# First batch of a two-layer hypergraph convolution: order of ReLUs, w2 splits, beta steps, sums and first aggregations

### Which function is being tuned?

```python
# x [128,128,512], adj [128,128,128]; W1 512->1024, W2 1024->512
def hypergraph_conv(x, adj, W, b):
    H = (adj != 0).astype(x.dtype)
    w = adj.reshape(N, -1)[:, :C]
    xw = jnp.einsum('ncd,hd->nch', x, W)
    Dn = 1 / einsum('nce,ne->nc', H, w)     # 0 where the sum is 0
    Be = 1 / H.sum(axis=1)                  # 0 where the sum is 0
    m = Be[:, :, None] * jnp.einsum('nce,nch->neh', H, xw)
    return Dn[:, :, None] * jnp.einsum('nce,neh->nch', H, m) + b
h = relu(hypergraph_conv(x, adj, W1, b1))
h = layer_norm(h, gamma, beta)
y = hypergraph_conv(h, adj, W2, b2)
out = _layernorm(x + y + x)
```

### Which lines change?

Only the order in the first batch is changed. ScalarE runs the ReLUs of tiles 0 and 1 ahead of the first splits of w2. VectorE makes three of the eight beta steps ahead of its first rl, one at tile 4, and four behind the block sums; the sums of tiles 5 to 7 (and squares 4 to 6) come behind the last rl; residuals and split_sum stand ahead of or behind first_norm in another order. On TensorE the transposes of the next operator move from (0, 3) to (0, 5), the fold from (1, 6) to (1, 3), the beta product from (2, 5) to (2, 2), and the first two aggregations from (3, 2) and (3, 6) to (2, 5) and (3, 3); the pairs are graph and tile of project.

```diff
         block = ctx.enter_context(nc.Block())
+        T_AT, FOLD_AT, BETA_AT, Y_AT, EARLY_BETA = (0, 5), (1, 3), (2, 2), ((2, 5), (3, 3)), 3
+        LATE_ADD = 5
         BE_STEPS, D_STEPS, VAR1_STEPS, SUM_STEPS = 3, 9, 6, HT - 1
         def summed(b, ht):
...
             def between_terms(b, i, ht, first, last_batch):
                 of_batch = pieces(b)
-                if i == 0 and ht == (3 if first else 1) and not last_batch:
+                if (i, ht) == (T_AT if first else (0, 1)) and not last_batch:
                     transpose_operator(b + 1)
-                if (i, ht) == (1, 6 if first else 2):
+                if (i, ht) == (FOLD_AT if first else (1, 2)):
                     statistics(b, last_batch)
-                if (i, ht) == (2, 5) and first:
+                if (i, ht) == BETA_AT and first:
                     weight_beta()
-                if (i, ht) == ((3, 2) if first else (2, 4 if last_batch else 3)):
+                if (i, ht) == (Y_AT[0] if first else (2, 4 if last_batch else 3)):
                     aggregate_y(b, of_batch[0])
-                if (i, ht) == (3, 6) and first:
+                if (i, ht) == Y_AT[1] and first:
                     aggregate_y(b, of_batch[1])
                 if i == GB and ht == 2:
...
             split_at(0, 3)
             split_w1(3)
             act.wait_ge(consts_loaded, 16)
-            split_w2(0)
-            split_w2(1)
-            split_w2(2)
+            split_w2_after = {1: (0, 1), 2: (2,), 3: (3,), 4: (4,), 5: (5,), 6: (6, 7)}
             def body(b, first, last_batch):
                 for ht in range(HT):
...
                         scale_edges(b + 1)
                     if ht == 6 and not last_batch:
                         scale_last_graphs(b + 1)
-                    if first and ht < HT - 3:
-                        split_w2(ht + 3)
+                    if first:
+                        for of_w2 in split_w2_after.get(ht, ()):
+                            split_w2(of_w2)
                 if not last_batch:
                     copy_gt(b + 1)
                 if first:
...
             split_at(0, 3)
             split_w1(3)
             dve.wait_ge(consts_loaded, 16)
-            split_w2_after = {0: (0, 1), 1: (2, 3), 3: (4,), 4: (5,), 6: (6, 7)}
+            for ht in range(EARLY_BETA):
+                add_beta(ht)
+            split_w2_after = {1: (0, 1), 2: (2,), 3: (3,), 4: (4,), 5: (5,), 6: (6,), 7: (7,)}
             residual_after = (3, 4)
-            beta_after = (0, 1, 3, 4)
             def body(b, first, last_batch):
                 of_batch = pieces(b)
...
                     dve.wait_ge(r_ready, HT * b + ht + 1)
                     dve.tensor_tensor(rl[:, ht], rr[:, ht % RS], rh[:, ht].bitcast(F32), ALU.subtract)\
                        .then_inc(rl_ready, 1)
-                    add_tile(b, ht)
-                    if ht > 1:
-                        add_square(b, ht - 1)
+                    if not first or ht < LATE_ADD:
+                        add_tile(b, ht)
+                        if ht > 1:
+                            add_square(b, ht - 1)
                     if ht == 1 and not first:
                         before = pieces(b - 1)[-1]
                         add_residual(b - 1, before)
...
                     if first:
                         for of_w2 in split_w2_after.get(ht, ()):
                             split_w2(of_w2)
-                        if ht in beta_after:
-                            add_beta(beta_after.index(ht))
+                        if ht == 4:
+                            for of_w2 in range(EARLY_BETA, HT // 2):
+                                add_beta(of_w2)
                     if ht == 2 and not last_batch:
                         edge_scales(b + 1)
                     if ht == 3:
...
                         scale_operator(b + 1)
                     if ht in residual_after and not first:
                         residual(b, residual_after.index(ht))
+                if first:
+                    for ht in range(LATE_ADD, HT):
+                        add_tile(b, ht)
+                        add_square(b, ht - 1)
                 sum_blocks(b, 0)
                 add_square(b, HT - 1)
                 sum_blocks(b, 1)
                 if first:
-                    add_beta(4)
-                    add_beta(5)
+                    for ht in range(HT // 2, HT):
+                        add_beta(ht)
+                    residual(b, 0)
+                    split_sum()
                 else:
                     residual(b, 2)
                 first_norm(b)
-                if first:
-                    add_beta(6)
-                    add_beta(7)
-                    residual(b, 0)
-                    split_sum()
-                    residual(b, 1)
                 centre(b, of_batch[0])
-                residual(b, 2 if first else 3)
+                residual(b, 1 if first else 3)
                 for i, piece in enumerate(of_batch[:GB - 1] if last_batch else of_batch):
                     if i > 1:
                         graph_statistics(of_batch[i - 2])
...
                         graph_variance(b, i - 2)
                     split_y(piece)
                     add_beta_term(b, i)
-                    if first and i == 1:
-                        residual(b, GB - 1)
+                    if first and i < 2:
+                        residual(b, i + 2)
                     if last_batch and i == 1:
                         shift_last()
                     if i > 0:
```

### What did one profiled run look like?

The page is one execution under the profiler, slowest core; times in us unless marked ns, Lnnn a source line. Parts: engine busy times, 40 slices in busy tenths (PEclk is TensorE's granted clock), DMA queues, the critical chain, the costliest instruction groups (busy, mean ns, idle before and its releaser), DMA issues.

```text
span 233.6 us, 3900 instructions; the slowest of 8 cores (231.4 to 233.6 us)
## 1 busy us (share of the span) xinstructions
PE 219.3 (94%) x1079; PEld 183.7 (79%) x1079; DVE 175.8 (75%) x375; ACT 111.9 (48%) x188; POOL 24.5 (10%) x42
## 2 busy tenths in 40 slices
PE   6799899899997999999999999999999999999970
PEld 6786688688786888888888888888888888888860
DVE  4465899993999699984975589976776579757883
ACT  2476989420324689622232888621133797502211
POOL 1000000000101330001021230001022230001222
PEclk9999999999999999999999999999999999999996
DMA  4899210500000002800500004000000004000013
GB/s 98 291 264 317 70 45 0 164 18 1 0 3 0 0 1 74 332 1 3 176 5 0 0 3 181 1 3 0 0 0 0 4 1 180 1 3 0 0 65 116
DMA packets 6181, 14.15 MB, mean 61 GB/s; under 512 B 528, under 2 KB 528, under 8 KB 5776
## 3 DMA queue, kind: packets, MB, share of 16 engines
q1 hardware_dynamic: 6160, 13.91, 18.2%
HBM read 9.71 MB, written 4.19 MB: 60 GB/s over the span
## 4 chain that ended last, share of the span: by engine, by line
PE 68%; DVE 11%; issue 6%; DMA 6%; ACT 3%; SPq 2%; POOL 1%; DVEq 1%; POOLq 0%; ACTq 0%
PE p_main L341 9%; PE p_main L345 9%; PE p_main L340 9%; PE p_main L467 8%; PE p_main L469 8%; PE p_main L468 8%; DMA x_sb<-w2t 6%; PE p_at L332 4%; ACT yh L638 2%; PE p_stat L467 2%; PE p_stat L469 2%; PE p_stat L468 2%; DVE resid L824 1%; PE p_agg L426 1%; DVE w2l L717 1%
## 5 line engine op out<-in xcount | busy, mean ns | idle before, releaser
L340 PE MATMUL p_main<-ath,w1h 128*128 128x512 f32 x128 | 50.5, 395 | 1.3 <-ACT rr L572 1.3
L341 PE MATMUL p_main<-ath,w1l 128*128 128x512 f32 x128 | 49.9, 390 | 0.0
L345 PE MATMUL p_main<-atl,w1h 128*128 128x512 f32 x128 | 49.3, 390 | 0.0
L467 PE MATMUL p_main<-w2h,rh 128*128 128x512 f32 x96 | 38.6, 402 | 0.0
L469 PE MATMUL p_main<-w2h,rl 128*128 128x512 f32 x96 | 37.5, 391 | 0.0
L468 PE MATMUL p_main<-w2l,rh 128*128 128x512 f32 x96 | 37.4, 390 | 0.0
L901 DVE TENSOR_TENSOR rl<-rr,rh 128x512 fp32r<-128x512 f32 x32 | 22.1, 689 | 12.6 <-ACT rr L572 12.5
L340 PEld LDWEIGHTS p_main<-ath,w1h 128*128 128x128 f32 x128 | 24.0, 188 | 6.8 <-issue 1.7
L345 PEld LDWEIGHTS p_main<-atl,w1h 128*128 128x128 f32 x128 | 24.0, 188 | 5.4 <-issue 0.3
L341 PEld LDWEIGHTS p_main<-ath,w1l 128*128 128x128 f32 x128 | 24.0, 188 | 4.8
L638 ACT ACTIVATE yh<-centred,small 128x512 fp32r<-128x512 f32 x15 | 10.8, 722 | 33.4 <-POOL small L1009 17.7
(11 more groups left out here) (123 smaller groups left out, 352.9 us busy)
## 6 DMA issues: line engine op xcount, KB each, us to landing
x_sb<-x SPq DMA_DIRECT2D x3, 1024.0 KB, 6.9
out<-t_sb SPq DMA_DIRECT2D x3, 1024.0 KB, 4.7
adjt_sb<-adjt SPq DMA_DIRECT2D x4, 256.0 KB, 4.5
x_sb<-x SPq DMA_DIRECT2D x2, 512.0 KB, 7.0
resid<-w1t SPq DMA_DIRECT2D x2, 512.0 KB, 10.9
x_sb<-w2t SPq DMA_DIRECT2D x1, 1024.0 KB, 14.2
t_sb<-w2t SPq DMA_DIRECT2D x1, 1024.0 KB, 9.5
out<-t_sb SPq DMA_DIRECT2D x4, 256.0 KB, 2.5
```

Source lines behind the costliest of these rows:

```text
L340: pe.matmul(p_main[ht % MAIN][:], w1h[:, dt, cols], ath[:, dt], start=dt == 0, stop=False)
L341: pe.matmul(p_main[ht % MAIN][:], w1l[:, dt, cols], ath[:, dt], start=False, stop=False)
L345: last = pe.matmul(p_main[ht % MAIN][:], w1h[:, dt, cols], atl[:, dt], start=False, stop=dt == DT - 1)
L467: pe.matmul(acc, rh[:, ht, rows], w2h[:, ht, piece.cols], start=ht == 0, stop=False)
```

### What were the times without the change?

| | before |
|---|---|
| time, median of 3 | 236.06 us (235.3 to 262.49) |
| profiled execution: time, span | 235.12 us, 233.6 us |
| spans of the 8 cores | 231.4 to 233.6 us |
| TensorE busy (PE) | 219.3 us, 94% |
| VectorE (DVE), ScalarE (ACT), GpSimd (POOL) busy | 175.8, 111.9, 24.5 us |
| chain that ended last, by engine | PE 68%, DVE 11%, issue 6%, DMA 6%, ACT 3% |

### Faster or slower?

Change in run time: -1.5%.

The changed kernel takes 232.43 us (median of 4; 232.06 to 232.81) against 235.68 us (median of 4; lowest 235.3) for the kernel before. One of the four runs of the kernel before was slow (262.49 us); the ratio, 0.9852 with a 95% interval of 0.9831 to 0.9873, is taken from fast runs alone. That is 1.5% faster (the two medians alone give 0.9862), inside the forecast range and near the forecast of 232.9 us.

A forecast was written before the change was run, and what follows sets the result against it. TensorE, busy 94% of the span, was taken to bound the kernel; removing three first-batch waits gives 3.5 us, less some tenths of new waits, about 3.1 us back, so 232.9 us, range 231.6 to 235.4.

The forecast's parts named there:

- some tenths: New TensorE waits from reduced slack at the fold, beta product and first aggregations, taking the 3.5 us gain to about 3.1 us.
- The sum of the waits: TensorE's three long first-batch waits, 1.29, 0.78 and 1.44 us: 3.51 us, all the change can give in this batch.
- The first wait: TensorE's 1.29 us until 24.28 us for the first ReLU, behind three w2 steps; ReLU starts near 20.3, wait goes.
- The second wait: TensorE's 0.78 us at 44.72 for g_sb; goes as VectorE's last rl ends sooner and the operator is wanted two terms later.
- The third wait: TensorE's 1.44 us at 73.94 for t_sb; should go because the chain to t_sb starts about 4 us sooner.
- The slack: Fold's margin behind the block sums falls from 4 us to about half a microsecond; beta product and first aggregations keep some tenths.
- The way to a slower time: VectorE late at sums, split_sum and yl; TensorE stands over 1.5 us at each of three places, ending near 237.5 us; slower by over 2%: 0.03.

### Why was the prediction right?

The forecast was 232.9 us from about 236: three waits of TensorE in the first batch (1.29 us for the first ReLU, 0.78 us for the scaled operator g_sb, 1.44 us for t_sb, together 3.51 us) would go, and some tenths of new waits would come. Measured were 232.43 us and a ratio of 0.9852 (0.9831 to 0.9873). The mechanism was right: the three waits went. Two of its sizes were not, and in part they cancelled.

**The main cause.** Three waits of TensorE in the first batch, which cost it 4.08 us from start to start, are gone, and the second batch begins on the slowest core at 70.87 us instead of 74.71: 3.84 us, of which 1.64 us had been won when the first projection began (39.15 to 37.51) and 2.20 us between there and the second batch (35.56 to 33.36). No arithmetic was removed. From the second batch to the last VectorE instruction both kernels take the same time (155.48 and 155.50 us), so nothing swallowed it; the span is 3.0 us shorter, since the last store took 0.8 us longer on that core.

**The sum of the waits: undersized.** The 3.51 us were called all that the change can give; 3.84 us were won to the second batch on the slowest core, 3.62 us on the median core. The listed idle time counts from the end of the product ahead in the profile, 0.39 us behind its start, but in a stretch without a wait the next product starts after 0.23 us. From start to start the three waits cost 1.45, 0.94 and 1.69 us, together 4.08 us.

**The first wait: right in kind, its worth smaller on most cores.** It was counted as 1.29 us, the wait of the slowest core. It depends on when w2 has landed: with ScalarE's old order alone put back it is 1.4 and 1.5 us on two cores, 0.5 to 0.7 us on three, and not listed on three. The ReLUs ahead of w2 also have a price that was not in the sum: in that kernel the fold and the first aggregation are not late, and the way from the first projection to the second batch is 0.40 us shorter (32.96 against 33.36). So the order is worth 0.84 us on the median core (1.24 less 0.40), and 0.5 us between the median times (232.91 against 232.43), where the intervals of the ratios meet at 0.9873.

**The second wait: right, with one of two reasons idle.** The prediction gave two reasons: VectorE is sooner, and the transposes of the operator stand two tiles later. With the transposes alone put back they start at 42.00 us, find g_sb ready since 41.29, and the kernel takes 232.03 us, ratio 0.9850. VectorE's shorter list is enough and the later place brought nothing. What the prediction did not single out is what the late sums carry: with the last additions made within the tiles again, TensorE waits 1.45 us for the w2l of the last tile, and the kernel takes 233.66 us. The waits stand in a row on VectorE; without the late sums the time won ahead of the first projection is lost again at its last tile. The change had also put that w2l behind the sums of tile 7 instead of behind tile 6, so how much of the 1.45 us belongs to that order is open.

**The third wait: right, mainly through the beta product.** The prediction had the chain to t_sb start about 4 us sooner; the first yh starts at 58.33 us instead of 62.79, 4.46 us sooner. At its old place the beta product sets that start: its result is copied by ScalarE to wbb just ahead of the first yh, so a later beta product makes every yh, yl and t_sb of the batch later. With the fold, the beta product and the first aggregations all at their old places the first yh comes 1.55 us later, TensorE waits 1.95 us for t_sb, and the kernel takes 234.69 us, part of it by a lower clock on some cores; with the beta product alone of these at its new place it takes 232.68 us, and the second batch follows the first projection after 33.34 us, as in the changed kernel (33.36). There the copy comes 0.34 us sooner still (19.84 against 20.18 us behind the first projection), yet the first yh does not: it waits for GpSimd's row scale of the first norm, as in the changed kernel. The new places of the fold and of the aggregations brought nothing that these runs show, nor did the new order of VectorE's steps behind the block sums (put back: 232.27 us, ratio 0.9849).

**The slack: thinner than forecast.** The fold was to have about half a microsecond. The block sums end at 50.81 us and the fold starts at 50.96, some 0.26 us late, so there is none. Together with the first three aggregations the new waits come to about 0.84 us. The prediction's "some tenths" were about 0.4 us (3.5 less 3.1), half of that. Against it stand the 0.57 us by which the old waits were undersized (4.08 against 3.51); that these errors, and the last store's 0.8 us, left the forecast 0.5 us from the measured time is partly luck. Some 0.6 us of the 3.84 us (4.08 less 0.84 is 3.24) is not accounted for by these waits; no other start of the batch before stands out by more than about 0.25 us. The two cores differ at the start as well: the first hidden product comes at 12.47 us before and at 12.91 us after.

**The way to a slower time** was that VectorE would reach the sums, the beta sum's low part and yl too late, with over 1.5 us lost at each of the fold, the beta product and the first aggregation. The losses are 0.26 us at the fold, none at the beta product, and 0.14 us at the first aggregation, where yl is late.

### What carries over to other kernels?

On an engine that is busy 94% of the span, list its waits, measure them from start to start, and add them up as an estimate of what a reordering can give (the listed idle times gave 3.51 us here, less than the 3.84 us that were won); then ask for each what it waits for, and follow that engine's list back. Moving a consumer later helps nothing if its producer was already made early enough, and one step that other work stands behind in a strict order (here, with the beta product late, a copy between it and the first normalised rows) can decide the whole chain, until another one does (here the row scale of the first norm). Put back one part at a time: of the parts of this change tried, the late sums and the beta product's place cost 1.2 us and more when undone, the order of the ReLUs 0.5 us, and three more (the place of the transposes, those of the fold and the aggregations, VectorE's order behind the block sums) could be undone at no measured cost. The beta steps ahead of the first rl and the new places of VectorE's splits of w2 were not put back alone.

### What did the runs show of the hardware?

With the fold, the beta product and the aggregations put back to their old places TensorE waited 1.93 to 1.95 us near 70 us on all eight cores, after an earlier wait of about 0.2 us. On cores 2, 3 and 6 the granted clock then fell to 0.50, the lower of the two levels (1.2 instead of 2.4 GHz), over some 3 to 4 us, a product took 0.63 us instead of 0.39, and 1.46 to 1.61 us more was lost; the other five cores stayed at 1.00. Behind the wait of 1.44 us in the kernel before it stayed at 1.00 on every core. So there a wait could cost nearly twice its length. The Trainium skill, in "TensorE: Matmul & The Clock Gate", section "What's actually happening", says that a gate passes only part of the clock's pulses, according to how busy the array has recently been; the rows of the three cores agree, with 0.50 behind the wait. Why the other five kept 1.00 behind the same wait, the rows do not show.

The last store, from the start of the last VectorE instruction to the end of the span, took 3.3 to 3.4 us on all eight cores before, and 3.4 us on cores 6 and 7 but 3.5 to 4.4 us on cores 0 to 5 after. In the run with VectorE's tail in its old order it was 4.0 and 3.8 us on cores 0 and 1, 4.75 and 4.7 us on cores 2 and 3, and 3.3 to 3.4 us on the other four. It is long on both cores of such a pair or on neither. Why was not tried.
